# The last layer norm inside the second layer's units, and another order in the fill of the rope attention

## What was changed

It has two parts.

The third stage is gone. Its function's name now holds the second stage (the old function returns at once). For each unit of the second layer, POOL adds `xs[0]` (loaded as `xa`) to the residual `x1` behind the shift copies of slot 1. The unit's result is not stored; one unit later, in slot 0, PE transposes it to bank `X0 + 1`, ACT copies it to `y`, and DVE takes the statistics; in slot 1 ACT makes the reciprocal root with Ln and Exp and DVE scales `y`, which is stored to `out`. `rs` now shares its buffer with `sq2`.

In the first stage, `ZEROTH` gives places for the first batch: its four query and key projections go to banks of their own at "weighted cosines", cosine and sine too, and the four products by DVE stand in one part. `THIRD` moves the third batch's positions, turns, angles, sines and weighted cosines to later parts.

```diff
+ZEROTH = {"q 0": (-6, 0), "q 1": (-6, 0), "k 0": (-6, 0), "k 1": (-6, 0), "high q": (-6, 1), "high k": (-6, 1), "mid q": (-6, 2),
+          "mid k": (-6, 2), "keep split": (-5, 0), "pack": (-5, 0)}
 THIRD = {"turn x": (0, 0), "values 0": (0, 1), "values 1": (0, 2), "node max": (1, 0), "node sums": (1, 1), "turn probs": (3, 1),
-         "keep probs": (3, 2), "positions": (3, 1), "turns 0": (3, 2), "angle 0": (3, 2), "turns 1": (3, 2), "angle 1": (4, 0),
-         "turns 2": (4, 0), "angle 2": (4, 1), "parts": (3, 2), "sines": (4, 1)}
+         "keep probs": (3, 2), "positions": (3, 2), "turns 0": (4, 0), "angle 0": (4, 1), "turns 1": (4, 2), "angle 1": (5, 0),
+         "turns 2": (5, 1), "angle 2": (5, 2), "parts": (4, 0), "sines": (5, 2), "weighted cosines": (6, 0)}
...
+        def rope_bank(b, n):
+            return (F, M0, M0 + 1, M0 + 2, M0 + 3, S0 + 1)[n] if b == 0 else F
...
                     if g == 0 and c == 0:
                         pe.wait_ge(S["late_in"], LATE)
+                        pe.wait_ge(S["turned"], 4)
...
-                            if t:
+                            if t and b >= 1:
                                 pe.wait_ge(S["cw_sb"], 2 * b + 1)
-                            pe.matmul(ps[:, F, :], spread[:, t, :], cs[:], start=True, stop=True).then_inc(S["rope_ps"], 1)
+                            pe.matmul(ps[:, rope_bank(b, t), :], spread[:, t, :], cs[:], start=True, stop=True).then_inc(S["rope_ps"], 1)
+                    if batch_at("weighted cosines", r, part) == 0:
+                        pe.wait_ge(S["front_in"], FRONT)
+                        for n in range(4):
+                            pe.matmul(ps[:, rope_bank(0, 2 + n), :], w_qk[:, n, :], xT[0][:], start=True, stop=True).then_inc(S["qk_ps"], 1)
                     for n, step in enumerate(("q 0", "q 1", "k 0", "k 1")):
                         b = batch_at(step, r, part)
-                        if b is not None:
+                        if b is not None and b >= 1:
...
-                            dve.tensor_tensor(turned[n // 2][:, n % 2, :], ps[:, F, :], cw[:, n % 2, :], ALU.mult).then_inc(S["turned"], 1)
+                            dve.tensor_tensor(turned[n // 2][:, n % 2, :], ps[:, rope_bank(b, 2 + n), :], cw[:, n % 2, :], ALU.mult).then_inc(S["turned"], 1)
...
+                    f = normed(g)
+                    if f is not None and i == 0:
+                        u = f + UNITS - BATCH
+                        pe.wait_ge(S["xo_sb"], u + 1)
+                        for t in range(TILES):
+                            last = pe.transpose(ps[:, X0 + 1, P * t:P * t + P], xT[u % 2][:, P * t:P * t + P], ident[:])
+                        last.then_inc(S["fin_ps"], 1)
...
+                    if f is not None and i == 0:
+                        act.wait_ge(S["fin_ps"], f + 1)
...
+                        act.activation(y[:], ps[:, X0 + 1, :].rearrange("p (i d) -> p i d", d=DIM), ACT.Copy).then_inc(S["fin_sb"], 1)
+                    if f is not None and i == 1:
...
+                        act.activation(lnf[:], mv[:, :, 1], ACT.Ln, bias=cols[:, 2:3]).then_inc(S["lnf_sb"], 1)
+                        act.wait_ge(S["lnf_sb"], f + 1)
+                        act.activation(rf[:], lnf[:], ACT.Exp, scale=-0.5).then_inc(S["rf_sb"], 1)
...
+                    if f is not None and i == 0:
+                        dve.wait_ge(S["fin_sb"], f + 1)
...
+                        for t in range(TILES):
+                            dve.bn_stats(st[:, t, :], y[:, t, :]).then_inc(S["st_sb"], 1)
+                        dve.wait_ge(S["st_sb"], TILES * (f + 1))
+                        for t in range(TILES):
+                            dve.bn_aggr(mv[:, t, :], st[:, t, :]).then_inc(S["mv_sb"], 1)
+                    if f is not None and i == 1:
+                        dve.wait_ge(S["rf_sb"], f + 1)
+                        for t in range(TILES):
+                            dve.tensor_scalar(y[:, t, :], y[:, t, :], mv[:, t, 0:1], rf[:, t:t + 1], ALU.subtract, ALU.mult).then_inc(S["y_sb"], 1)
...
                         pool.wait_ge(S["h2_sb"], 2 * (tail + 1))
+                        if tail >= UNITS - BATCH:
+                            b = tail - (UNITS - BATCH)
+                            pool.wait_ge(S["xa_in"], 16 * (b + 1))
+                            pool.tensor_tensor(x1[:], x1[:], xa[:], ALU.add).then_inc(S["xa_sb"], 1)
```

More of the change, by code:

```diff
@@ L226, in batch_at @@
             first, where = WHEN[step]
-            for b, places_of in ((1, SECOND), (2, THIRD)):
+            for b, places_of in ((0, ZEROTH), (1, SECOND), (2, THIRD)):
                 if places_of.get(step) == (r, part):
@@ L230, in batch_at @@
             b, off = divmod(r - first, PAIRS)
-            if off or where != part or not 0 <= b < BATCH or b == 1 and step in SECOND or b == 2 and step in THIRD:
+            if off or where != part or not 0 <= b < BATCH or b < 3 and step in (ZEROTH, SECOND, THIRD)[b]:
                 return None
@@ L750, in from_bank @@
                             act.wait_ge(S["rope_ps"], 2 * b + t + 1)
-                            act.activation(cw[:, t, :], ps[:, F, :], ACT.Copy).then_inc(S["cw_sb"], 1)
+                            act.activation(cw[:, t, :], ps[:, rope_bank(b, t), :], ACT.Copy).then_inc(S["cw_sb"], 1)
                     b = batch_at("node totals", r, part)
@@ L898, in local_attention_layers, with final_layernorm @@
 def local_attention_layers(nc, io, xs):
+    return
+def final_layernorm(nc, io, xs, out):
     ctx = ExitStack()
@@ L933, in local_attention_layers @@
         xT = ring(2, "xT", [P, SEQ])
-        x1, h2, sq2, rs, hn = (sb(n, [P, SEQ]) for n in ("x1", "h2", "sq2", "rs", "hn"))
+        x1, h2, sq2, hn = (sb(n, [P, SEQ]) for n in ("x1", "h2", "sq2", "hn"))
+        rs = sq2
         gl = sb("gl", [P, 3, SEQ])
+        xa, y = sb("xa", [P, SEQ]), sb("y", [P, TILES, DIM])
+        st, mv = sb("st", [P, TILES, 6]), sb("mv", [P, TILES, 2])
+        lnf, rf = sb("lnf", [P, TILES]), sb("rf", [P, TILES])
         ps = ctx.enter_context(nc.psum_tensor("b_ps", [P, 8, SEQ], F32))
@@ L941, in local_attention_layers @@
             max_ps max_sb mS_sb mT_ps mT_sb sT_ps E_sb pv_ps rd_sb on_sb ot_ps oT_sb
-            wo_ps x1_sb h2_sb hc_ps sq2_sb var_ps lnv_sb rs_sb hn_sb g_ps gl_sb a_ps u_sb w2_ps xo_sb""", "b")
+            wo_ps x1_sb h2_sb hc_ps sq2_sb var_ps lnv_sb rs_sb hn_sb g_ps gl_sb a_ps u_sb w2_ps xo_sb
+            xa_in xa_sb fin_ps fin_sb st_sb mv_sb lnf_sb rf_sb y_sb out_stored""", "b")
         heads = "p (h d) -> p h d"
@@ L986, in slot, with normed @@
             return i, n, turned, pair, before, tail
+        def normed(g):
+            f = g // TILES - 4 - (UNITS - BATCH)
+            return f if 0 <= f < BATCH else None
         with nc.Block() as block:
@@ L1055, in load_x @@
                     l, b = divmod(u, BATCH)
-                    if u >= 2:
+                    if u - 2 >= UNITS - BATCH:
+                        sp.wait_ge(S["fin_ps"], u - 2 - (UNITS - BATCH) + 1)
+                    elif u >= 2:
                         sp.wait_ge(S[f"stored{u % 2}"], 16 * (u // 2))
@@ L1071, in move_values, with load_first, store_normed @@
                     sp.dma_start(dst[64:P, 1:TILES, :, :], src[64:P, 0:TILES - 1, :, :]).then_inc(S[f"v_moved{u % 2}"], 16)
+                def load_first(b):
+                    if b >= 1:
+                        sp.wait_ge(S["xa_sb"], b)
+                    sp.dma_start(xa[:], xs[0, b]).then_inc(S["xa_in"], 16)
+                def store_normed(b):
+                    sp.wait_ge(S["y_sb"], TILES * (b + 1))
+                    sp.dma_start(out[b].rearrange("(i p) e -> p i e", p=P), y[:]).then_inc(S["out_stored"], 16)
                 load_h(0)
                 for k in range(UNITS + 4):
+                    if 0 <= k - 3 - (UNITS - BATCH) < BATCH:
+                        load_first(k - 3 - (UNITS - BATCH))
+                    if 0 <= k - 5 - (UNITS - BATCH) < BATCH:
+                        store_normed(k - 5 - (UNITS - BATCH))
                     if k + 1 < UNITS:
                         load_h(k + 1)
-                    if k >= 4:
+                    if 4 <= k < UNITS - BATCH + 4:
                         store(k - 4)
@@ L1082, in _ @@
                         move_values(k - 1)
+                store_normed(BATCH - 1)
                 for u in TWO:
-                    sp.wait_ge(S[f"stored{u}"], 16 * (UNITS // 2))
+                    sp.wait_ge(S[f"stored{u}"], 16 * ((UNITS - BATCH) // 2))
+                sp.wait_ge(S["out_stored"], 16 * BATCH)
             @block.tensor
@@ L1097, in values_of_pair @@
                         pe.wait_ge(S["max_sb"], 2 * maxima_taken(g - 1) - 2)
+                    if g % TILES == 1 and normed(g) is not None:
+                        pe.wait_ge(S["fin_sb"], normed(g) + 1)
                     for w in range(2 * TILES):
@@ L1340, in _ @@
```

(43 more changed lines are left out.)

## The computation

```python
pos = cumsum(node_probs) - node_probs            # node_probs = softmax(x @ Wr), 16 heads, 4 nodes
cos_w, sin_w = weighted cosines and sines of pos and pos's neighbours
q_r = q * cos_w + rotate_half(q) * sin_w         # k_r likewise; heads of 8 channels
scores = q_r @ k_r.T * SCALE + log(node_probs @ node_probs.T + 1e-8), causal
x = layernorm(x + softmax(scores) @ v @ Wo)      # first stage

y = x
for l in range(2):                               # second stage: local attention, window 64, 8 heads
    y = y + local_attention(shift(y) @ wqkv[l]) @ wo[l]
    h = layernorm(shift(y)) * ln_g + ln_b
    y = y + (a * gelu(g)) @ w2[l] + b2           # a, g = halves of h @ w1[l] + b1
out = layernorm(x + y)                           # last norm
```

## The kernel as it stood

| | |
|---|---|
| median of 3 runs | 1393.14 us (1391.42 to 1393.2) |
| the profiled execution | 1393.53 us, its span 1391.9 us |
| PE busy | 1179.3 us (85%) |
| DVE busy | 921.1 us (66%) |
| ACT busy | 677.7 us (49%) |
| POOL busy | 589.6 us (42%) |
| granted TensorE clock, mean | 0.941 |

### Profiler output for the unedited kernel

The page is one execution under the profiler, slowest core; times in us unless marked ns, Lnnn a source line. Parts: engine busy times, 40 slices in busy tenths (PEclk is TensorE's granted clock), DMA queues, the critical chain, the costliest instruction groups (busy, mean ns, idle before and its releaser), DMA issues. The chain is left out here.

```text
span 1391.9 us, 37894 instructions
## 1 busy us (share of the span) xinstructions
PE 1179.3 (85%) x15917; PEld 625.9 (45%) x15917; DVE 921.1 (66%) x1480; ACT 677.7 (49%) x1054; POOL 589.6 (42%) x659
## 2 busy tenths in 40 slices
PE   4356999999989888167899999999999999999851
PEld 2122333333333333034666655666556665666411
DVE  7778797978966662057676667766677666674226
ACT  3323656666565545123455455554555555554320
POOL 4565356374562300336445554355543555432000
PEclk9776999999999999679999999999999999999965
DMA  1432336243352420421101121011110122101023
GB/s 51 102 90 52 78 71 133 51 102 88 68 124 52 91 41 10 142 51 43 44 10 44 52 52 39 22 44 52 51 48 14 44 52 51 43 3 52 18 70 121
DMA packets 64371, 82.23 MB, mean 59 GB/s; under 512 B 9890, under 2 KB 48076, under 8 KB 63180
## 3 DMA queue, kind: packets, MB, share of 16 engines
q1 hardware_dynamic: 57712, 76.45, 22.5%
q10 hardware_dynamic: 6492, 3.38, 0.8%
HBM read 42.61 MB, written 22.02 MB: 46 GB/s over the span
## 5 line engine op out<-in xcount | busy, mean ns | idle before, releaser
L1527 POOL TENSOR_TENSOR b_W<-b_W,b_rot 128x512 f32<-128x512 f32 x128 | 160.3, 1273 | 286.8 <-DVE b_rot L1454 286.8
L578 DVE TENSOR_REDUCE a_mN<-a_ps 128x2 f32<-128x256 f32 (+3 forms) x256 | 202.3, 817 | 61.1 <-PE a_ps L378 60.7
L698 ACT ACTIVATE a_E<-a_ps 128x768 f32<-128x768 f32 (+1 forms) x192 | 168.8, 879 | 136.8 <-PE a_ps L404 134.1
L418 PE MATMUL a_ps<-a_E,a_v 128*36 128x512 f32 (+3 forms) x1024 | 176.7, 445 | 18.7 <-DVE a_Ot L598 10.3
L1173 PE MATMUL b_ps<-b_w_qkv,b_hT 128*128 128x512 f32 x384 | 185.8, 619 | 6.1 <-DMA b_hT<-xs 4.6
L1453 DVE TENSOR_TENSOR b_W<-b_ps,b_tab 128x512 f32<-128x512 f32 x128 | 87.8, 686 | 124.3 <-ACT b_sq L1330 124.3
L1322 ACT ACTIVATE b_E<-b_ps 128x512 f32<-128x512 f32 x128 | 69.4, 595 | 155.1 <-PE b_ps L1141 155.1
L1490 POOL TENSOR_TENSOR b_W<-b_W,b_rn 128x512 f32<-128x512 f32 x128 | 129.9, 1042 | 2.4
L372 PE MATMUL a_ps<-a_k,a_q 48*64 48x128 bf16 (+3 forms) x1024 | 78.5, 307 | 37.4 <-DVE a_mN L578 18.8
L1173 PEld LDWEIGHTS b_ps<-b_w_qkv,b_hT 128*128 128x128 f32 x384 | 68.5, 192 | 79.4 <-issue 63.3
L418 PEld LDWEIGHTS a_ps<-a_E,a_v 128*36 128x36 f32 x1024 | 46.0, 112 | 109.1 <-issue 62.8
(11 more groups left out here) (188 smaller groups left out, 2611.9 us busy)
## 6 DMA issues: line engine op xcount, KB each, us to landing
a_Pq<-kept_probs SPq DMA_DIRECT2D x128, 72.0 KB
b_v_even<-b_v SPq DMA_DIRECT2D x16, 520.0 KB, 5.3
b_v_even<-b_v SPq DMA_DIRECT2D x16, 390.0 KB, 6.2
split_rows<-a_s SPq DMA_DIRECT2D x16, 384.0 KB, 2.7
a_q<-split_rows SPq DMA_DIRECT2D x32, 192.0 KB, 4.5
a_k<-split_rows SPq DMA_DIRECT2D x32, 192.0 KB, 5.8
split_rows<-a_s SPq DMA_DIRECT2D x16, 256.0 KB, 2.1
b_xT<-xs SPq DMA_DIRECT2D x16, 256.0 KB, 2.7
```

Source lines behind the costliest of these rows:

```text
L418: last = pe.matmul(ps[64 * e:64 * e + NODES * AUG, PV, P * j:SEQ], v2[:, j, at:at + NODES * AUG], E[g % 2][:, e, E_OFF[j]:E_OFF[j] + E_COL ...
L578: dve.tensor_reduce(mN[G_ % 2][:, i, 2 * pp:2 * pp + 2], ps[:, first:first + 2, off:off + P * i + P], AX_X, ALU.max).then_inc(S["max_sb"], 1)
L698: act.activation(E[g % 2][:, :, CHUNK_OFF[c]:CHUNK_OFF[c] + n], ps[:, S0:S0 + 2, 0:n], ACT.Exp, scale=SCALE_A).then_inc(S["E_sb"], 1)
L1527: pool.tensor_tensor(w, w, r, ALU.add).then_inc(S["add_sb"], 1)
```

## A guess before measuring

PE was taken as the limit in the layer stage (busy over 90%) and after the first stage's start. The terms summed as 1393 - 40 + 9 - 8 = 1354 us; likeliest 1353 us, range 1344 to 1363.

## Timing with the edit

| | before | after |
|---|---|---|
| median | 1392.28 us (4 runs) | 1349.8 us (4 runs, 1349.15 to 1352.01) |
| the profiled execution, its span | 1393.53, 1391.9 us | 1349.46, 1347.7 us |
| PE busy | 1179.3 us (85%) | 1174.9 us (87%) |
| DVE busy | 921.1 us (66%) | 914.1 us (68%) |
| POOL busy | 589.6 us (42%) | 599.7 us (44%) |

What follows compares the result with a forecast made beforehand.

Steps and rivals of the forecast that it cites:

- The end: Behind the last residual add: only the eighth norm stays exposed, 9 us instead of 49, so minus 40 us.
- The second layer: Layer stage, PE busy over 90%: added transposes, GpSimd, ScalarE and VectorE work cost plus 9 us.
- The transposes: Second layer: four more per batch cost PE 0.7 to 1.1 us, 6 to 9 us in all.
- The stalls: Second layer: extra ScalarE and VectorE work can hold PE for some tenths of a us.
- The fill: First stage's start: new order and spreading together give minus 8 us, reaching the end because PE is the limit afterwards.
- The fill, by part: First stage: 7 us at the first maxima from the first batch's order, 1 more from spreading the third batch's turns.
- PE is nearly idle until the first batch's rope products are packed: First stage: separate banks end the last product some 9 us earlier; GpSimd's splitting then limits, leaving 7 us.
- Spreading moves VectorE work without removing any: 1 more: First stage: spreading the third batch's turns only moves VectorE work, worth 1 us.
- The strongest way to the other side: Second layer: PE stalls over 5 us per unit, ScalarE awaiting transposes; about 1395 us; same 0.01, slower 0.02.

## Review

### Why the prediction held in its sum, and two of its steps did not

The time was predicted at 1353 us (1344 to 1363) and is 1349.8. The main cause of the gain is the moved last norm: with it alone the kernel took 1358.65 us against 1392.46 before. Its trace and that of the full change agree that the work from the second layer's first result to the end falls from 312.9 to 277 us.

- The end. Predicted: 49 us behind the last residual add become 9, minus 40, because loads, barriers and two rounds of norms leave the path. Measured: 49.1 become 7.9, minus 41.3. The exposed tail is the last batch's alone: transposes 0.7, copy 0.6, statistics and aggregates 1.3, root 0.5, scaling 1.1, and 3.5 us for the store and the end of the program. This step held.
- The second layer. Predicted: plus 9, of which the transposes' own PE time 6 to 9 and some tenths of stalls. Measured: plus 5.3 in the trace of the full change, and differently made up. From its first unit's result to its seventh's (the units 9 to 15) it is 5.8 us more than before in all five traces that have the moved norm whole; the last unit is 0.1 to 2.4 us shorter than before, at granted clocks from 0.81 to 0.94, and no price of the norm can be read from it. The transposes were mis-sized because the mean of 280 ns for one was multiplied by four; consecutive ones overlap, and four start within 0.44 us of PE's time (from 1248.61 to 1249.05 in the trace of the kernel after). With statistics, root and scaling left out for seven batches and the transposes kept, 2.4 of the 5.8 us were left. The stalls were mis-sized the other way: the left-out work is worth 3.5 us. The units with projections lose only 0.4 us each. The larger part comes in the two units without them, 14 and 15 (2.4 and 1.9 us), where PE waits for DVE's scaled head outputs 1.5 and 1.1 us longer than before.
- The fill, the first stage's start before PE is kept busy, in sum. Predicted minus 8; without both parts of the first stage's change the kernel takes 8.9 us more (1358.65 against 1349.8), and on the kernel before they are worth 6.0. This held, but the sum is right by luck: the two parts that make it up came out the other way round.
- The fill, by part. Predicted: 7 us from the first batch's order and 1 from spreading the third batch's turns, that is, from placing its positions, angles and sines in later parts. Measured: 2 to 3 from the order (1358.65 to 1356.69 without the spreading, 1352.03 to 1349.8 with it) and 5 to 7 from the spreading (1358.65 to 1352.03, 1356.69 to 1349.8); the lower figures of the spreading and the upper of the order come out when each kernel is set against the kernel before on its own chip. The step "PE is nearly idle until the first batch's rope products are packed" named the right wait but not the next one. The products themselves came as predicted, the last 9.5 us earlier, and GpSimd made its six splitting passes in a row in 8.6 us (predicted 7.6), but it was not the limit behind them. PE's first score does come 7.1 us earlier (59.41 against 66.47), but scores are of use only when DVE takes their maxima, and DVE, in order, has the second batch's positions and angles ahead of them: it ends these at 65.0 against 67.3, 2.3 us earlier. It also makes them more slowly: now GpSimd splits queries and keys at the same time, and a tensor_scalar of 128x512 by DVE, with one input (that at 49.7 us before, at 45.3 after), takes 1.26 us beside GpSimd's passes where it took 0.43 with GpSimd idle. The Trainium skill, "GPSIMD Engine Reference", section "Specifications", says that GpSimd's SBUF interfaces are shared with VectorE and names contention with instructions in a 2-port mode or with two SBUF inputs; this case's trace agrees for two SBUF inputs: of two scalar_tensor_tensor of 128x512 the one at 62.75 us, beside a pass of GpSimd, takes 1.63 us and the one at 64.42, with GpSimd idle, 0.69. In which mode the tensor_scalar ran the trace does not show. Loading the third batch's input earlier, so that PE had three results ready for DVE, left the first maximum at 65.2 us and the time at 1349.02: it is DVE's queue that holds the maxima, not the load.
- "Spreading moves VectorE work without removing any: 1 more." The premise is right (DVE is busy 9.8 of 10 us from 96 to 106 us either way) and the conclusion wrong. At the old places 7.1 us of this work stand in one piece in front of a maximum (96.3 to 103.4 us in the kernel before), and PE, whose next bank this maximum frees, stands still for 7.4 us:

```profile
104.50 0.64 PE L372 MATMUL a_ps<-a_k,a_q 48*64 48x512 bf16 x4 [7.36 <-DVE a_mN L578]
```

With the old places in the otherwise changed kernel, PE did 0.86 us of work in these 10 us, its next scores waiting for that maximum; spread out, it did 7.11. What counts here is not the amount of work on the full engine but how long PE's bank waits in its queue.

The strongest way to the other side was said to be a stall of over 5 us per unit in the second layer, through ScalarE waiting for the added transposes. It did not come: no unit lost more than 2.4 us, the longest single wait of PE that grew there is 1.5 us (0.4 before), and it is for DVE.

Not told apart: the passage between the stages takes 162.6 to 166.0 us in the eight traces, without order by program. The full change has 166.0, the kernel that leaves out the arithmetic of seven norms, and is the same up to there, 162.8, and the kernel before 164.1. So the 1.9 us that one pair of traces shows there are left as the spread of single executions.

### What to carry to other kernels

A short last stage behind a barrier is paid for in full, with its loads, and work of the same size woven into a loop that PE bounds costs a fraction: here 41 us became 5. What it costs there is mostly the wait that it causes in an in-order engine's queue, in the last rounds above all, where less work hides a wait. Placing it behind what the bounding engine waits for next should save a part of the 3.5 us; no run here tried it. And when an engine is full for a stretch, look not only at how much it has to do but at the longest piece that stands in front of the operation that frees a buffer: cutting pieces of up to 7.1 us gave 5 to 7 us without removing an instruction.

### What the hardware showed

The first stage's fill runs at another granted clock from execution to execution. Between 66 and 76 us it was 0.70 in the trace of the kernel after and 0.50 in that of the same stage in front of the old norm, and also 0.50 where only the third batch's input was loaded earlier; from the first maximum to the eleventh it took 16.1 us in the first, 17.7 and 17.5 in the others. That is 1.5 us of 1350, nearly as much as the first batch's new order is worth. PE was busy 9.19, 9.27 and 7.88 of the 10 us, and had stood still for some 19 us ahead of its first score in all three.

The length of the second layer's last unit, too, goes with its clock, whatever the kernel: 25.4 us at a granted clock of 0.93 or 0.94, 26.2 at 0.87 and 27.2 to 27.8 at 0.81 or 0.82. One pair of traces can't price a change of 1 to 2 us in such a stretch.

A transfer of 256 KB behind eight others in one queue, issued at 56.8 us, released PE at 65.9: 9 us, while the DMA engines were busy throughout (the profile's share for 56 to 66 us is 1.02). Issued at 41.3 us it held up nobody: PE's transposes of it began at 60.5 us without a wait for the load.
